# A five-layer graph network: groups of three destinations per one-hot tile instead of six, more attribute steps ahead, and the last node tile's two pieces stacked

**Profile.** How to read it: one execution, slowest core, us unless ns; L and a number is a source line. 1 busy time by engine, 2 the same in 40 slices (tenths; PEclk the granted TensorE clock), 3 DMA queues, 4 the chain that set the end, 5 groups by cost and what they waited for, 6 DMA issues and landing times.

```text
span 712.5 us, 13509 instructions
## 1 busy us (share of the span) xinstructions
PE 646.5 (91%) x5338; PEld 411.0 (58%) x5338; DVE 370.3 (52%) x769; ACT 262.1 (37%) x552; POOL 95.3 (13%) x63
## 2 busy tenths in 40 slices
PE   0688999899999997799999799997999997999976
PEld 0566888676666653485555655553755556555546
DVE  5799999999999972742120440212421205310124
ACT  0257877555555541641010620113510107111132
POOL 5322489521111110000000000000000000000000
PEclk9999999899999998899999899999999999999988
DMA  3792000000000000000000000000000000100032
GB/s 104 226 274 78 3 3 3 2 2 1 1 2 1 1 1 2 1 29 2 2 1 0 1 29 0 0 0 0 29 0 0 0 0 0 30 2 2 0 90 91
DMA packets 13975, 18.07 MB, mean 25 GB/s; under 512 B 3625, under 2 KB 8146, under 8 KB 13922
## 3 DMA queue, kind: packets, MB, share of 16 engines
q1 hardware_dynamic: 10482, 15.65, 7.6%
q0 software_dynamic: 3440, 1.66, 1.1%
HBM read 15.68 MB, written 1.60 MB: 24 GB/s over the span
## 4 chain that ended last, share of the span: by engine, by line
PE 56%; DVE 3%; ACT 1%; issue 0%; POOLq 0%; DVEq 0%
PE bank L1004 37%; PE bank L1068 9%; PE bank L1039 7%; PE bank L1033 2%; DVE bn_stats L1232 1%; ACT h L1122 1%; DVE h L1253 0%; PE bank L1044 0%; ACT aggT L1113 0%; DVE h L1254 0%; ACT bn_small L1135 0%; PE bank L1051 0%; DVE h L1272 0%; DVE bound_row L1212 0%; DVE bn_small L1248 0%
## 5 line engine op out<-in xcount | busy, mean ns | idle before, releaser
L1004 PE MATMUL bank<-adj,h_pieces 128*128 (+1 forms) x1400 | 270.8, 353 | 0.0
L1004 PEld LDWEIGHTS bank<-adj,h_pieces 128*128 128x128 f16 x1400 | 135.8, 97 | 134.2 <-issue 8.7
L1232 DVE BATCH_NORM_STATS2 bn_stats<-bank 128x6 f32<-128x450 f32 (+1 forms) x70 | 43.8, 629 | 234.1 <-PE bank L1039 230.1
L671 ACT ACTIVATE adj<-bank 128x450 bf16<-128x450 f32 x175 | 96.3, 550 | 93.5 <-PE bank L565 92.9
L1113 ACT ACTIVATE aggT<-bank 128x450 f32<-128x450 f32 x28 | 15.3, 546 | 275.9 <-PE bank L1039 242.4
L320 DVE TENSOR_TENSOR h<-iota_a,key_a 128x900 bf16<-128x900 bf16 x175 | 110.8, 633 | 0.0
L565 PE MATMUL bank<-h 128*128 128x150 bf16 x1050 | 101.5, 232 | 7.8 <-DVE h L320 6.7
L320 DVE TENSOR_TENSOR h<-iota_lo,h 128x768 bf16<-128x768 bf16 x175 | 101.1, 578 | 1.5 <-PE bank L565 0.7
L565 PEld LDWEIGHTS bank<-h 128*128 128x128 bf16 x1050 | 72.6, 99 | 46.0 <-DVE h L320 31.0
L326 PE MATMUL bank<-adj,h_pieces 128*128 128x450 bf16 x350 | 82.8, 352 | 1.0 <-POOL adj L414 1.0
L414 POOL TENSOR_TENSOR adj<-adj,ident 128x128 bf16<-128x128 bf16 (+13 forms) x31 | 65.3, 2111 | 137.7 <-ACT adj L671 137.7
(11 more groups left out here) (121 smaller groups left out, 284.6 us busy)
## 6 DMA issues: line engine op xcount, KB each, us to landing
adj<-attr SPq DMA_DIRECT2D x2, 1683.0 KB, 18.8
adj<-attr SPq DMA_DIRECT2D x1, 1963.5 KB, 25.6
weights<-wpack SPq DMA_DIRECT2D x5, 323.0 KB, 3.1
out<-h SPq DMA_DIRECT2D x6, 256.0 KB
adj<-attr SPq DMA_DIRECT2D x1, 1122.0 KB, 8.3
h<-mpack SPq DMA_DIRECT2D x5, 179.0 KB, 2.4
adj<-attr SPq DMA_DIRECT2D x1, 561.0 KB, 3.8
adj<-order SPq DMA_DIRECT2D x2, 202.0 KB, 4.1
```

The costliest lines, as they stand in the source:

```text
L671: nc.scalar.activation(out_view(u), bank_view(u % CNT_BANKS), ACT.Copy).then_inc(s_ev, 1)
L1004: last = nc.tensor.matmul(agg_ps[b][:, 0:CW], hp[:, k, s, :], adj[:, k, ds(c * CW, CW)], start=(k == 0 and s == 0), stop=stop and s == PIE ...
L1232: V.bn_stats(stats[:, h, ds(c * 6, 6)], w1_ps[b][h][:, 0:cols]).then_inc(st_last if last and h == 1 else st_done, 1)
```

**Starting point.**

| what | value |
|---|---|
| median of 3 runs | 714.98 us (713.18 to 715.35) |
| the profiled execution's own time | 714.28 us |
| its span in the profile | 712.5 us |
| TensorE busy | 646.5 us (91%) |
| VectorE busy | 370.3 us (52%) |
| ScalarE busy | 262.1 us (37%) |
| GpSimd busy | 95.3 us (13%) |
| VectorE busy from 100 to 250 us | 49.67, 49.21 and 50.00 of each 50 us |
| TensorE busy in the same three stretches | 46.81, 49.10 and 49.52 us |

**Computes.**

```python
h = jnp.maximum(_layernorm(x, axis=-1), 0.0)
for l in range(5):
    edge_emb = edge_attr @ EW[l].T + EB[l]
    agg_x = jax.ops.segment_sum(h[src], dst, num_segments=3125) + h
    agg_e = jax.ops.segment_sum(edge_emb, dst, num_segments=3125) + EB[l]
    z = jnp.concatenate([agg_x, agg_e], axis=1) @ W1[l].T + B1[l]
    z = relu(batchnorm_over_nodes(z, BNW[l], BNB[l]))
    h = z @ W2[l].T + B2[l]
    if l < 4: h = relu(h)
out = x + h
```

**Patch.** Groups become 3 destinations wide with one tile of 128 edge slots; a strip has 6 groups and still 6 tiles. `a_oh` becomes 76 columns per tile (75 and one of padding) instead of 150. In each of the seven chunks of 150 groups, the two groups with the most edges get a second tile: the groups' starts go through DRAM, VectorE picks the two, GpSimd gathers their further edges and adds the counted columns into `adj` at a column read from memory. The keys come in nine blocks, the first of 60 groups. Six attribute steps instead of two stand ahead of the strips, and the first attribute rows are loaded earlier. The checks on the input's order move from ahead of the strips to strips 74 to 82. The first layer's products begin at strip 68 instead of 74. The low piece of the last node tile moves to partitions 64 to 116 of the tile of its high piece, the 53 rows of `adj` are copied there by DMA, and both pieces are then one matmul: 49 instead of 50 for a chunk.

```diff
-GW = 6
-SG = 3
+GW = 3
+SG = 6
-T = 2
-WIN = T * P
+WIN_G = P
+WIN = 2 * P
+AP = AW + 1
-GB = 106
-BLOCKS = -(-GROUPS // GB)
+STRIPS0, GB = 10, 126
+BLOCK0 = STRIPS0 * SG
+BLOCKS = 1 + -(-(GROUPS - BLOCK0) // GB)
+OV = 2
-LEAD = 2
-ATTR_PARTS = ((0, 2), (2, 6), (6, 12), (12, 18), (18, 25))
+LEAD = 6
+ATTR_PARTS = ((0, 2), (2, 4), (4, 9), (9, 16), (16, 25))
-AGG0_AT, AGG0_SPAN = 74, 100
+PICK_AT, OV_KEYS_AT, CHECK_AT = 32, 45, 74
+OV_AT = (56, 60, 74, 99, 124, 149, 170)
+AGG0_AT, AGG0_SPAN = 68, 106
...
+        def half_of(s):
+            return hp[UPPER * s:UPPER * s + LAST_ROWS, NODE_TILES - 1, 0, :]
+        def pieces_of(k):
+            return range(PIECES if k < NODE_TILES - 1 else 1)
...
# SyncE
+                    for c in range(CHUNKS):
+                        sp.wait_ge(s_own, own_before(c))
+                        sp.wait_ge(s_ov, OV * (c + 1))
+                        if c >= 1:
+                            sp.wait_ge(s_copy, 16 * c)
+                        sp.dma_start(adj[UPPER:UPPER + LAST_ROWS, NODE_TILES - 1, c * CW:(c + 1) * CW],
+                                     adj[0:LAST_ROWS, NODE_TILES - 1, c * CW:(c + 1) * CW]).then_inc(s_copy, 16)
...
# GpSimd
+                    def add_overflow(c):
+                        pool.wait_ge(s_ev, max(strip_at((c + 1) * CSTRIPS - 1), overflow_at(c)) + 1)
+                        pool.wait_ge(s_own, own_before(c))
+                        if c == 0:
+                            pool.wait_ge(s_pcol, 16)
+                        for i in range(OV):
+                            n = c * OV + i
+                            col = pool.value_load(ov_col[0:1, n:n + 1], min_val=c * CW, max_val=(c + 1) * CW - GW)
+                            nc.gpsimd.tensor_tensor(adj[:, :, ds(col, GW)], adj[:, :, ds(col, GW)],
+                                                    ov_st[:, c % 2, i * AW:(i + 1) * AW].rearrange("p (k m) -> p k m", m=GW),
+                                                    ALU.add).then_inc(s_ov, 1)
...
# VectorE
+                    def one_hots(n, g, tiles):
+                        if n >= SLOTS:
+                            dve.wait_ge(s_cnt, n - SLOTS + 1)
+                        equal(lo_oh[:, n % SLOTS, 0:tiles * P], iota_lo, key_lo[:, g:g + tiles], P, tiles)
+                        equal(a_oh[:, n % SLOTS, 0:tiles * AP], iota_a, key_a[:, g:g + tiles], AP, tiles).then_inc(s_oh, 1)
+                    def pick_overfull():
+                        dve.wait_ge(s_ranges, 32)
...
+                        steps.then(V.max(top[:, :], ranked))
+                        for i in range(OV):
+                            last = V.scalar_tensor_tensor(chosen[:, i, :], ranked, top[:, i:i + 1], first_e, ALU.is_equal,
+                                                          ALU.mult, accum_out=pick_f[:, 0, i:i + 1])
...
                     for u in range(STRIPS):
-                        equal(lo_oh[:, u % SLOTS, :], iota_lo, key_lo[:, SG * u:SG * u + SG].rearrange("p g j t -> p (g j) t"),
-                              P, SG * T)
-                        equal(a_oh[:, u % SLOTS, :], iota_a, key_a[:, SG * u:SG * u + SG].rearrange("p g j t -> p (g j) t"),
-                              AW, SG * T).then_inc(s_oh, 1)
+                        for c in range(CHUNKS):
+                            if u == OV_AT[c]:
+                                dve.wait_ge(s_kout, 2 * (BLOCKS + 1))
+                                one_hots(overflow_at(c), KEYG + c * OV, OV)
+                        dve.wait_ge(s_kout, 2 * (block_of(u) + 1))
+                        one_hots(strip_at(u), SG * u, SG)
                         if u + LEAD < STEPS:
                             dst_one_hots(u + LEAD)
...
# TensorE
-                        for g in range(SG):
-                            for j in range(T):
-                                n = g * T + j
-                                last = nc.tensor.matmul(cnt_ps[u % CNT_BANKS][:, g * AW:(g + 1) * AW], lo[:, n * P:(n + 1) * P],
-                                                        a[:, n * AW:(n + 1) * AW], start=(n == 0), stop=(j == T - 1),
-                                                        skip_group_check=True)
+                        for g in range(tiles):
+                            last = nc.tensor.matmul(cnt_ps[n % CNT_BANKS][:, g * AW:(g + 1) * AW], lo[:, g * P:(g + 1) * P],
+                                                    a[:, g * AP:g * AP + AW], start=(g == 0), stop=True,
+                                                    skip_group_check=True)
...
                     c = CHUNKS - 1
                     pe.wait_ge(s_own, len(PIECES_OWN))
+                    pe.wait_ge(s_ov, OV * CHUNKS)
                     pe.wait_ge(s_agg0_ev, c - 1)
                     for k in range(NODE_TILES):
+                        if k == NODE_TILES - 1:
+                            pe.wait_ge(s_copy, 16 * CHUNKS)
                         last = agg0_products(k, c, agg0_ps[c % 2], k == NODE_TILES - 1)
...
                         def products(k, stop):
-                            for s in range(PIECES):
+                            for s in pieces_of(k):
                                 last = nc.tensor.matmul(agg_ps[b][:, 0:CW], hp[:, k, s, :], adj[:, k, ds(c * CW, CW)],
-                                                        start=(k == 0 and s == 0), stop=stop and s == PIECES - 1)
+                                                        start=(k == 0 and s == 0), stop=stop and s == pieces_of(k)[-1])
...
                     def low_piece(l, u):
-                        V.scalar_tensor_tensor(hp_view(u, 1), unit_view(0, u), 0.0, hp_view(u, 0), ALU.max,
+                        low = hp_view(u, 1) if u < UNITS - 1 else half_of(1).unsqueeze(1)
+                        V.scalar_tensor_tensor(low, unit_view(0, u), 0.0, hp_view(u, 0), ALU.max,
                                                ALU.subtract).then_inc(hp_done, 1)
```

More of the change, by code:

```diff
@@ L57 @@
 PIECES = 2
+UPPER = 64
 LN_SCALE = 1024.0
@@ L92, in then, with in_block, base_of, block_of @@
         self.engine.wait_ge(self.sem, self.base + self.n)
+def in_block(b):
+    return BLOCK0 if b == 0 else GB
+def base_of(b):
+    return 0 if b == 0 else BLOCK0 + (b - 1) * GB
+def block_of(u):
+    return 0 if u < STRIPS0 else 1 + (u - STRIPS0) // (GB // SG)
+def starts_strip(b):
+    return b + 6 if b >= 2 else -1
+def keys_strip(b):
+    return 2 * b + 14 if b >= 2 else 3
+def strip_at(u):
+    return u + sum(at <= u for at in OV_AT)
+def overflow_at(c):
+    return OV_AT[c] + sum(at < OV_AT[c] for at in OV_AT)
 def window_of(i, q):
@@ L130, in agg0_steps, with gin_program @@
     return [(j // NODE_TILES, j % NODE_TILES) for j in range(n) if AGG0_AT + j * AGG0_SPAN // n == u]
-def gin_program(nc, x, first, dst_lin, pair_lin, order, dst_win, src, dst, attr, consts, wpack, mpack, out, rest_dram):
+def gin_program(nc, x, first, dst_lin, pair_lin, order, dst_win, src, dst, attr, consts, wpack, mpack, out, rest_dram, starts, picks):
     assert COLS % CHUNKS == 0 and CW % SC == 0 and CHUNKS % 2 == 1 and UNITS % 2 == 1
@@ L304, in gin_program @@
             s_own = sem("own_edges_added")
+            s_copy = sem("last_tile_copied")
             s_agg0 = sem("first_layer_chunk")
             s_agg0_ev = sem("first_layer_chunk_out")
+            s_sdram = sem("starts_stored")
+            s_ranges = sem("group_ranges_loaded")
+            s_pick = sem("overfull_groups_picked")
+            s_pdram = sem("picked_columns_stored")
+            s_pcol = sem("picked_columns_loaded")
+            s_ovp = [sem(f"overflow_pairs{i}_loaded") for i in range(OV)]
+            s_ov = sem("overflow_added")
             cnt_ps, att_ps, stack_ps, agg0_ps = banks[0:CNT_BANKS], banks[3:5], banks[5], banks[6:8]
@@ L367, in _ @@
                                  x[(NODE_TILES - 1) * P:N_NODES, :]).then_inc(s_x, 16)
-                    for m in range(2, len(ATTR_PARTS)):
+                    for m in range(3, len(ATTR_PARTS)):
                         attr_rows(m)
@@ L371, in _ @@
                     sp.dma_start(mp, mpack[0]).then_inc(l_mp, 16)
+                    sp.wait_ge(s_start, BLOCKS)
+                    sp.dma_start(starts[0:BLOCK0].rearrange("(p b) -> p b", b=1), start_i[0:BLOCK0, 0:1]).then_inc(s_sdram, 16)
+                    for b in range(1, BLOCKS):
+                        sp.dma_start(starts[base_of(b):base_of(b) + GB].rearrange("(p b) -> p b", b=1),
+                                     start_i[0:GB, b:b + 1]).then_inc(s_sdram, 16)
+                    sp.wait_ge(s_sdram, 16 * BLOCKS)
@@ new lines, in _ @@
+                    for at, out in ((0, first_e), (1, next_e)):
+                        sp.dma_start(out, starts[at:at + GROUPS].rearrange("(c j) -> c j", c=CHUNKS)).then_inc(s_ranges, 16)
+                    sp.wait_ge(s_pick, 1)
+                    sp.dma_start(picks.rearrange("(c i) -> c i", c=CHUNKS), pick_col).then_inc(s_pdram, 16)
+                    sp.wait_ge(s_pdram, 16)
```

(145 more changed lines are left out.)

268 lines of the change are left out of this document (162 added, 106 removed).

**Forecast.** VectorE was taken to bound the strips, with TensorE limiting part of the gain, and TensorE the layers. 18 us in the strips, less 3 at their end, plus 6.7 in the layers, about 22 us: 693 us, range 685 to 703.

**Effect.** Faster: a run takes 4.5% less time than it did.

The changed kernel takes 683.16 us (median of 4 runs, 681.71 to 683.77) against 715.16 us (713.18 to 716.65): a ratio of 0.9549, 95% interval 0.9519 to 0.9579. Spans of the two profiled executions: 712.5 and 680.8 us.

What follows compares the result with a forecast made beforehand.

Steps and rivals of the forecast that it cites:

- VectorE's narrower one-hot: In the strips: second one-hot cut from 900 to 456 elements, about 0.2 us less in each of 175, 35 to 40 us.
- the work that the change adds: On VectorE: seven second tiles, four more blocks, picking of full groups and order checks, some 15 to 18 us together.
- four attribute one-hots: Four one-hots of 629 ns move from the strips into the wait at the start, 2.5 us gained.
- the start: Ahead of the first strip: no term for a shorter wait; only four attribute one-hots were to move into it.
- TensorE as a limit: Late in the strips: only about a fifth is slack, so VectorE's net 20 to 24 us counts as 18 us.
- The end of the strips: The last chunk waits for two more GpSimd additions of about 0.9 us and a register load each, 3 us lost.
- The stacked last tile: One matmul fewer in each of 28 later-layer and 7 first-layer chunk sums, at 0.19 us, 6.7 us gained.
- The way to the other side: Fourteen new GpSimd additions held up beside busy VectorE, some 4 us waiting per seven chunks, about 721 us; slower 0.03.

**Why the prediction had the right direction and too small a gain.**

**The main cause: VectorE's narrower one-hot.** The forecast said that VectorE sets the pace of the strips and that the second one-hot, cut from 900 to 456 elements, would give it 35 to 40 us, less 15 to 18 us for the work that the change adds and with 2.5 us back for four attribute one-hots that leave the strips. This mechanism was right, and its sizes nearly so. With the one-hot alone put back to 900 elements, the changed kernel took 720.04 instead of 683.16 us, 36.9 us more, and the strips took 249.7 instead of 215.4 us, 34.3 us more; TensorE's matmuls read 75 columns in both, so it was not their width that gained this. With equal width, all else that changed made the strips 14.5 us longer than before the change (249.7 against 235.2 us), where the forecast's terms make 12.5 to 15.5 us. Together the strips went from 235.2 to 215.4 us, 19.8 us. Of the one-hots that left the strips less came than 2.5 us: with two attribute steps ahead instead of six the strips were 1.1 us longer.

**The step that failed: the start.** The forecast took the wait for the gathers ahead of the first strip as given; a shorter one was a term that it put at nothing without a reason. In fact the first strip was copied out at 19.5 instead of 28.2 us, 8.7 us earlier. The change replaced gathers of 106 rows by gathers of 60 and 126 rows. The kernel before with blocks of 105 groups instead of 106, and nothing else changed, took 706.65 instead of 714.6 us; its first strip came at 20.5 us and its gather queue needed 640 packets instead of 3440 for nearly the same bytes. So most of the 8.7 us is the row count, as far as a run on the kernel before can show it. In the trace the packets of a gather of 106 rows fit two equal shares of 53 rows, with at most 3 under way at once; those of 105, 60 and 126 rows fit 15, 15 and 14 shares, with 13 to 16 under way at once.

The Trainium skill, in "DMA: Bandwidth & Descriptors", section "Why a DMA increments its semaphore by 16 and not by 1", gives a rule for DMAs in general, without naming indirect gathers: a DMA is spread over the largest number of engines up to 16 that divides the slowest dimension of both of its sides. By that rule 106 rows get 2 engines, 105 get 15, 60 get 15 and 126 get 14; the packet sizes and the 8.0 us agree with it, though the trace doesn't name the engine of a packet.

The wait could be seen before the prediction: VectorE waited 6.05 us for the second gather, and the gather's row count stood in the code.

**TensorE as a limit.** The forecast cut VectorE's net gain of 20 to 24 us to 18 us, because TensorE was shown busy almost all the time and was thought to have a fifth of slack. The strips gave 19.8 us, so this discount was about 2 us too large. There was something to discount: VectorE waited 4.3 us for TensorE in the changed kernel and 0.7 us before, but 3.6 of the 4.3 us lie from 130 to 163 us. Late in the strips, where the forecast saw the limit, it waited 0.8 us from 163 to 234 us, and there the loads of the count matmuls waited for VectorE 22.8 of 71 us, against 11.1 of 50 us before. The count matmuls, now of 75 columns, took 69.9 instead of 101.5 us of TensorE's busy time. So TensorE, shown busy for 49.10 of 50 us from 150 to 200 us before the change, was not the limit there; the wait column of its loads was the better witness.

**The end of the strips and the layers.** The wait for two more GpSimd additions at the end was put at 3 us; the step from the last strip's copy to the last chunk's first product grew from 1.0 to 3.2 us, 2.2 us. The stacked last tile was put at 0.19 us in each of 35 chunk sums; a sum fell from 9.51 to 9.31 us, 0.20 us. Six of the first layer's seven sums run beside the strips, where VectorE sets the pace, so only the last one counts, 0.2 us. Of the 5.6 us that 28 sums make in the four later layers 3.7 us are in the profiled spans, since the projection's matmuls, untouched by the change, took 1.5 us longer there; their time goes with the granted clock (a block of 100 took 11.53 us at 1.00 of full speed and 14.05 us at 0.81). In the first layer 1.4 us went the other way, at a granted clock of 0.89 instead of 0.86.

**The way to the other side** was that GpSimd's fourteen additions would be held up beside a busy VectorE and start the products late, for about 721 us. It started from a mean of 2.1 us for the additions before, of which one single addition of 30.0 us makes nearly half; their median was 825 ns. They took 458 ns on average and TensorE's products did not wait for them before the end of the strips; only the last two cost something.

The sum: 8.7 us at the start, 19.8 us in the strips, 2.2 us lost behind them, and 0.2, 1.4 and 3.7 us gained in the first layer and the later ones make 31.6 us of the 31.7 us between the two spans. Against the forecast's sum of nothing at the start, 18 us in the strips, 3 us lost and 6.7 us gained, 8.7 us of the 10 us that were missed lie at the start and about 2 us in the strips; the end and the layers nearly cancel (0.8 us better and 1.4 us less).

**What to carry to other kernels.**

Before sizing an indirect gather, look at its number of rows: 105 instead of 106 was worth 8.0 us here. Where one engine runs with next to no idle time and the others' waits name it, a cut in its elements comes through nearly whole, here 36.9 us of the 40.6 us by which the one-hots' busy time differed (113.2 against 72.6 us), even if TensorE is shown busy all the time. A wait for a DMA on the chain is a term of the sum like any other: ask what sets its length, and whether the change touches it.

**What the runs showed of the hardware that was not expected.**

- Gathers ahead of the first strip: with 106 rows the second one's data was read by VectorE 8.9 us after its issue began (13.47 to 22.33 us), with 105 rows 3.3 us after (11.77 to 15.03 us).
- GpSimd's additions of the self edges took 2111 ns on average beside 900-element one-hots, 744 ns beside 456-element ones, and 2230 ns when the one-hots alone were made wide again. Single ones make much of this: the longest took 30.0, 5.7 and 16.3 us, and the medians are 825, 536 and 712 ns. The Trainium skill ("SBUF — State Buffer", section "SBUF: two separate sides") says that a GpSimd instruction that reads SBUF and a VectorE instruction with two SBUF inputs take a shared port in turn, each for its whole instruction; that additions slow down with VectorE's width fits it, but no run here shows the port. TensorE's products waited for these additions only at the end of the strips.
- ScalarE's copy of 450 columns took 550 ns with 6 bf16 elements to a run and 916 ns with 3. From 152 to 235 us ScalarE is busy 80.15 of 83 us, beside VectorE's 80.42 us, so it is close to being the next limit. The trace speaks against its holding the strips back already: from 163 to 234 us TensorE's waits of 22.8 and 3.2 us before the count matmuls are for VectorE, VectorE waits 0.8 us for TensorE, and none of the waits listed for that stretch names a copy of ScalarE for either. A faster copy was not tried.
